# Four attention layers: projections dealt to other PSUM banks, and one moved behind the last transposes of each unit

### Which function is being tuned?

```python
q = (norm(x) @ Wq); k = (norm(kv) @ Wk); v = (norm(kv) @ Wv)      # 16 heads
scores = q @ k.T * scale + mask        # layer 0: + relative positions + segments
                                       # layer 1: keys are x itself, 117 of them
probs = softmax(scores)
out = (probs @ v) @ Wo                 # added to the residual, then feed-forward
```

### What was edited?

The tables of all four layers change. A key (i, part) is a place in the unit; `banks` lists the bank of each successive projection of a kind.

- Layer 0: the output projection W goes from (2, 0) to a new place (7, 1), between the transposes of head 7 and the weighings of heads 6 and 7. K goes from two banks to one, V to banks 2, 1, 2, T and W from bank 1 to bank 0, G from bank 1 to banks 0 and 1 in turn.
- Layers 1 and 2: W goes from (5, 0) and (6, 0) to (7, 1), between the weighings of heads 6 and 7. In layer 2 V and T swap banks.
- Layer 3: V goes from (2, 0) to (7, 1), and to bank 2.
- VectorE's `evacuate_part` now takes the late K of (i, 0) ahead of what belongs to (i, 1).

```diff
--- before.py
+++ after.py
@@ -113,19 +113,19 @@
 WIDE = [(0, CT), (CT, CT), (2 * CT, CT)]
 LAYERS = [
     Layer(0, 64, C, WIDE,
-          {(0, 0): "Q", (0, 1): "V", (1, 1): "TV", (2, 0): "WV", (2, 1): "G", (3, 0): "G", (4, 0): "GK", (4, 1): "G",
-           (5, 0): "GK", (5, 1): "G", (6, 0): "K", (6, 1): "G", (7, 0): "KG"},
-          {"K": [0, 2], "V": [0, 2], "Q": [1], "T": [1], "W": [1], "G": [1]}, {"Q_own": 0, "Q_position": 1, "Q_content": 6, "split": 3}),
+          {(0, 0): "Q", (0, 1): "V", (1, 1): "TV", (2, 0): "V", (2, 1): "G", (3, 0): "G", (4, 0): "GK", (4, 1): "G",
+           (5, 0): "GK", (5, 1): "G", (6, 0): "K", (6, 1): "G", (7, 0): "KG", (7, 1): "W"},
+          {"K": [2], "V": [2, 1, 2], "Q": [1], "T": [0], "W": [0], "G": [0, 1]}, {"Q_own": 0, "Q_position": 1, "Q_content": 6, "split": 3}),
     Layer(1, 64, KEYS1, [(0, KEYS1)],
-          {(0, 0): "Q", (1, 0): "K", (1, 1): "V", (3, 0): "T", (5, 0): "W"},
+          {(0, 0): "Q", (1, 0): "K", (1, 1): "V", (3, 0): "T", (7, 1): "W"},
           {"Q": [0], "V": [0], "W": [1], "K": [1], "T": [1]}, {"Q_sum": 3, "K_sum": 4, "split": 6}),
     Layer(2, 64, C, WIDE,
-          {(0, 0): "Q", (2, 0): "K", (4, 0): "T", (5, 0): "V", (6, 0): "W"},
-          {"Q": [2], "V": [2], "W": [1], "K": [1], "T": [1]},
+          {(0, 0): "Q", (2, 0): "K", (4, 0): "T", (5, 0): "V", (7, 1): "W"},
+          {"Q": [2], "V": [1], "W": [1], "K": [1], "T": [2]},
           {"Q_sum": 3, "K_sum": 4, "Q_hi": 4, "K_hi": 6, "Q_lo": 5, "K_lo": 6, "split": 7}),
     Layer(3, 16, C, WIDE,
-          {(0, 0): "QK", (1, 1): "K", (2, 0): "V", (4, 1): "T", (5, 1): "W"},
-          {"Q": [0], "K": [1, 2], "V": [0, 2], "T": [2], "W": [2]}, {"split": 4}),
+          {(0, 0): "QK", (1, 1): "K", (4, 1): "T", (5, 1): "W", (7, 1): "V"},
+          {"Q": [0], "K": [1, 2], "V": [2], "T": [2], "W": [2]}, {"split": 4}),
 ]
 
 
@@ -708,7 +708,7 @@
 
         def evacuate_part(u, j, par, i, part):
 
-            for m in uses[i, part] + (uses[i, 0] if part else []):
+            for m in (uses[i, 0] if part else []) + uses[i, part]:
                 k = order[m][0]
                 late = n == 0 and k == "K"
                 if runs(AUX_WINDOW[k], u) and late == (m not in uses[i, part]):
```

### What did one profiled run look like?

How to read it: one execution, slowest core, us unless ns; L and a number is a source line. 1 busy time by engine, 2 the same in 40 slices (tenths; PEclk the granted TensorE clock), 3 DMA queues, 4 the chain that set the end, 5 groups by cost and what they waited for, 6 DMA issues and landing times. The chain is left out here.

```text
span 5933.3 us, 129684 instructions
## 1 busy us (share of the span) xinstructions
PE 5175.2 (87%) x38469; PEld 4724.8 (80%) x38469; DVE 3629.4 (61%) x10398; ACT 3678.6 (62%) x9987; POOL 1164.4 (20%) x836
## 2 busy tenths in 40 slices
PE   2889898999999787888887979999999898999999
PEld 1777787777778686777776868888888798888988
DVE  3666666666666564555555657777776665555565
ACT  3566656666666454666664468888888345666665
POOL 0333333333333100111110012222221000000000
PEclk9999999999999897999998989999999899999999
DMA  4333333333333311000001121111111111111111
GB/s 140 102 101 103 101 103 99 102 101 103 102 99 102 119 37 42 15 15 15 16 15 39 45 71 43 41 46 45 41 43 37 38 42 47 41 42 43 42 41 33
DMA packets 286032, 363.51 MB, mean 61 GB/s; under 512 B 93014, under 2 KB 269392, under 8 KB 285904
## 3 DMA queue, kind: packets, MB, share of 16 engines
q1 hardware_dynamic: 285904, 361.88, 21.2%
HBM read 234.25 MB, written 127.56 MB: 61 GB/s over the span
## 5 line engine op out<-in xcount | busy, mean ns | idle before, releaser
L461 PE MATMUL a_ps<-a_values,a_probsT 121*100 121x64 f32 (+2 forms) x10240 | 1208.9, 247 | 202.0 <-ACT a_probsT L879 109.7
L461 PEld LDWEIGHTS a_ps<-a_values,a_probsT 121*100 121x100 f32 (+1 forms) x10240 | 1092.4, 168 | 329.7 <-ACT a_probsT L879 149.1
L765 ACT ACTIVATE a_scores<-a_scores,a_expbias 100x361 f32<-100x361 f32 (+1 forms) x2048 | 1118.1, 548 | 229.5 <-DVE a_recip L669 100.4
L446 PE MATMUL a_ps<-w_ident,a_scores 100*121 100x100 f32 (+1 forms) x5120 | 871.6, 268 | 30.9 <-ACT a_scores L765 29.1
L446 PEld LDWEIGHTS a_ps<-w_ident,a_scores 100*121 100x121 f32 (+1 forms) x5120 | 774.1, 185 | 85.3 <-ACT a_scores L765 63.7
L642 DVE CUSTOM_DVE_ANT_0 a_scores<-a_ps,a_mask 100x361 f32<-100x361 f32 x1024 | 544.9, 532 | 323.6 <-PE a_ps L430 200.1
L941 POOL TENSOR_TENSOR a_src_lo<-a_src,a_src_hi 128x724 fp32r<-128x724 f32 (+1 forms) x128 | 192.0, 1500 | 2182.4 <-ACT a_src_hi L873 2182.3
L879 ACT COPY a_probsT<-a_ps 121x300 f32<-121x300 f32 (+1 forms) x1024 | 375.6, 367 | 349.6 <-PE a_ps L446 340.9
L926 POOL TENSOR_TENSOR a_scores<-a_scores,w_cmask 100x1444 f32<-100x1444 f32 x128 | 386.8, 3022 | 1009.6 <-DMA a_scores<-relpos_skew 1002.1
L663 DVE COPY a_probsT<-a_ps 121x300 f32<-121x300 f32 (+1 forms) x1024 | 423.4, 413 | 194.6 <-PE a_ps L446 191.6
L642 DVE CUSTOM_DVE_ANT_0 a_scores<-a_ps,a_scores 100x361 f32<-100x361 f32 x512 | 272.0, 531 | 372.8 <-POOL a_scores L926 188.0
(11 more groups left out here) (251 smaller groups left out, 12637.0 us busy)
## 6 DMA issues: line engine op xcount, KB each, us to landing
relpos_skew<-a_relpos SPq DMA_DIRECT2D x128, 718.8 KB
a_scores<-relpos_skew SPq DMA_DIRECT2D x128, 564.1 KB
a_src<-in_ctxT SPq DMA_DIRECT2D x96, 361.0 KB, 3.2
a_ctx_v<-in_ctxT SPq DMA_DIRECT2D x64, 361.0 KB, 3.1
attn_out<-a_yout SPq DMA_DIRECT2D x96, 100.0 KB
f_y<-attn_out SPq DMA_DIRECT2D x24, 400.0 KB
x_normT<-f_zT SPq DMA_DIRECT2D x48, 200.0 KB, 3.4
a_queriesT<-x_normT SPq DMA_DIRECT2D x96, 100.0 KB, 2.1
```

Of the source, the lines that this page charges most:

```text
L446: mm = pe.transpose(ptb[i % 2][0:cn, t * T:(t + 1) * T], S[wpar][:, i, c0:c0 + cn], W["ident"][0:T, 0:T])
L461: mm = pe.matmul(out, PT[i % 2][0:cn, t * T:(t + 1) * T], v, start=(t == 0), stop=(t == last))
L765: act.activation(s, s, ACT.Exp, bias=nb[wpar][:, i:i + 1], scale=1.0, accum_out=sums[wpar][:, i:i + 1]).then_inc(probs.sem, 1)
```

### How long did it take before?

| | |
|---|---|
| time, median of 3 | 5927.83 us |
| the profiled execution, its span | 5935.22 us, 5933.3 us |
| TensorE busy, matmuls | 5175.2 us (87%) |
| VectorE, ScalarE busy | 3629.4 us (61%), 3678.6 us (62%) |
| mean granted clock of TensorE | 0.971 |
| layer 0's copy of K by ScalarE (L777), mean | 456 ns |
| exponential of one head (L765), mean over all layers | 548 ns |

### What was predicted before the run?

TensorE was taken to bound all four attention layers, so only its idle time could be won: -110 - 30 - 10 + 30 = -120 us for layers 0 to 3, giving 5812 us, range 5740 to 5890.

### What happened to the run time?

The changed kernel takes 6644.71 us (median of 4, 6622.65 to 6651.12) against 5930.94 us before (median of 4). The profiled execution took 6648.33 us, with a span of 6646.5 us. 120 us less were forecast; 714 us more were measured.

What follows compares the result with a forecast made beforehand.

Steps and rivals of the forecast that it cites:

- the waits that W's new place and the banks would remove: Layer 0: TensorE's waits for the last probsT copy, Q's bank and the scores' single bank would go, 49 + 61 + 65 = 175 us.
- the new ones (64 us): Layer 0: K, left with one bank, waits for ScalarE's copies and VectorE's subtractions; 1 us per unit, 64 us charged.
- -110 us: Layer 0 as a whole: 175 us of removed waits against 64 us of new ones, so 110 us shorter.
- the change could win only idle time: All four attention layers: TensorE bounds them, busy 1683 of 1870 us in layer 0, so only its idle time can be won.
- forecast a gain: Layer 1: 39.5 us of waiting in 51 units for the last probsT copy would be filled by W; 30 us won.
- The prediction charged 30 us: Layer 3: V's scalings delay ScalarE, so the wait for VectorE's first probsT copy grows some 0.5 us per unit, +30 us.
- was to win 10 us: Layer 2: a wait of only 12.3 us for the last probsT copy, of which 10 us were counted as won.
- The strongest bad case of the prediction: K's bank stalls (+154 us in layer 0) and layer 3's doubled wait (+67 us) against 175 + 40 us won: near 5935 us.

### Why was the prediction wrong?

**The cause of the outcome.** The kernel became 714 us slower (5930.94 to 6644.71 us), and 386 us of that come from one wait on SyncE in layer 0. Over the four layers TensorE was idle for 396 us more and busy for 309 us more, the latter at a lower granted clock. SyncE's rows show its DMAs issued in the order of its program, and in each odd unit the store of the attention output, which waits for W, stands ahead of the relative-position stores and loads that the next unit's scores need. With W last in the unit those went out after the unit's end, and TensorE stood for up to 11.5 us in each odd unit, 335.5 us in all. With nothing but that store moved behind them, every wait kept, the kernel took 6258.95 us and layer 0 went from 2236 to 1846 us (1861 us before).

**The step that failed: TensorE's idle time in layer 0 was weighed against TensorE, VectorE and ScalarE only.** The prediction listed the waits that W's new place and the banks would remove (175 us) and the new ones (64 us), and said -110 us. The waits it named did go, those of T (output transposes), G (relative scores) and the last weighing, and K's single bank cost 81 to 85 us for the 64 us charged. What was missing is who else waits for W. SyncE did, and the reading was in the old profile: SyncE's output store waited 144.4 us for VectorE's evacuation of W in 1400 us of layer 0, harmlessly, since it was issued 8.7 us ahead of the next relpos store. It had 8.7 us to lose, and W's result moved by 18.2 us within the unit. The other 9.5 us are nearly the whole stall: the relpos store went out 10.2 us later in the unit, and V stood still for 10.7 us.

**A second step: TensorE's busy time was taken as fixed.** The prediction said that the change could win only idle time, and gave the granted clock no term. 309 of the four layers' 705 us are busy time: 184 us in layer 3, 81 us in layer 0, 45 us in layer 1.

**Layer 0 without the stall: right in kind, too large.** 110 us were forecast, 15 us measured. K's bank came 20 us dearer, and waits of K and V for the context split (48 us) and of G for Q's high half (19 us), which had no term, appeared. W in mid-unit had covered most of them: with W put back there and the new banks kept, the first was 11 us and the second absent, but V waited 70 us for Q's bank and the layer took 1869 us.

**Layer 1: a wait put in the wrong place.** The prediction took TensorE's 39.5 us of waiting for ScalarE's probsT copy as the wait of the last weighing and forecast a gain. The timeline of the kernel before shows it at the weighing of head 1, behind V; the last weighing followed its transposes without a gap:

```profile
2813.84 0.25 PE L446 MATMUL a_ps<-w_ident,a_scores 100*117 100x100 f32 x1
2814.94 0.39 PE L461 MATMUL a_ps<-a_values,a_probsT 117*100 117x64 f32 x2 [0.85 <-ACT a_probsT L879]
...
2819.77 0.27 PE L446 MATMUL a_ps<-w_ident,a_scores 100*117 100x100 f32 x1
2820.18 0.58 PE L461 MATMUL a_ps<-a_values,a_probsT 117*100 117x64 f32 x4
```

So W had nothing to fill there, and had filled something where it was. In the changed kernel, VectorE and then TensorE:

```profile
3211.57 1.14 DVE L533 TENSOR_TENSOR a_queries<-a_rope_cos,a_rope_swapped 64x400 f32<-64x400 f32 x2
3212.74 0.28 DVE L642 CUSTOM_DVE_ANT_0 a_scores<-a_ps,w_mask 100x117 f32<-100x117 f32 x1
...
3212.94 0.26 DVE L663 COPY a_probsT<-a_ps 117x100 f32<-117x100 f32 x1
```

```profile
3213.26 0.39 PE L461 MATMUL a_ps<-a_values,a_probsT 117*100 117x64 f32 x2 [1.29 <-DVE a_probsT L663]
```

The copy of head 4 stands behind the sum of the rotated queries, and W's matmuls had covered that. The layer became 114 us longer: 69 us of idle time and 45 us of slower matmuls (135 us at 1.2 GHz, 18 us before). With W put back into the middle of the unit in this layer alone it took 871 us again, and the kernel 6538.49 us.

**Layer 3: the loss was there, by another mechanism, and six times as large.** The prediction charged 30 us because V at the end of the unit would delay ScalarE. The wait that was to grow did not (59.0 us in 56 units before, 55.2 us in 53 after). The layer still became 180 us longer, all of it matmul time: TensorE ran at 1.2 GHz for 449 us instead of 26 us. One fall of the clock in the changed kernel, 3 us a row, with the same place of the unit before it first:

```profile
6006.00:6009.00 3.00, 1.91 (x19) 1.78 (x19) 2.56 (x9) 1.63 (x6) 0.00 (x0) 1.00 0.56 166
6009.00:6012.00 3.00, 3.00 (x29) 3.00 (x29) 1.91 (x8) 2.18 (x6) 0.42 (x1) 1.00 0.00 0
...
6018.00:6021.00 3.00, 3.00 (x23) 3.00 (x23) 1.37 (x5) 2.71 (x10) 0.00 (x0) 1.00 0.07 25
6021.00:6024.00 3.00, 1.93 (x18) 1.64 (x16) 2.55 (x8) 2.00 (x7) 0.00 (x0) 1.00 0.00 0
6024.00:6027.00 3.00, 3.00 (x20) 2.98 (x19) 1.35 (x5) 1.00 (x3) 0.00 (x0) 0.59 0.00 0
6027.00:6030.00 3.00, 3.00 (x17) 2.98 (x16) 1.23 (x4) 0.83 (x3) 0.00 (x0) 0.50 0.00 0
...
6036.00:6039.00 3.00, 3.00 (x22) 3.00 (x21) 0.00 (x0) 1.07 (x4) 0.00 (x0) 0.63 0.00 0
```

A wait of 1.07 us, then heads without a large projection, and the clock falls to half and stays there until V's matmuls at the unit's end have run. The unit before it had the same matmuls and a wait of 1.09 us, and its clock held: in this layer the clock fell 30 times in 64 units, in every second or third one, and 28 of those times it stayed down for 13.7 us or more. What decides between two such units no run shows. Before the change the same wait was followed, one head later, by V's 12 matmuls; the clock fell 7 times, for 3.4 us each. With V computed a second time at that old place, its result unused, the layer took 1056 us instead of 1178 us although it had more to do: under 1 us at 1.2 GHz, with the wait unchanged (58.5 us in 54). The Trainium skill, "TensorE: Matmul & The Clock Gate", section "A second HAM failure mode: psum-queue depth-cycling", says that short idle times between groups of matmuls can make the clock swing between its levels. In the trace here a gap of 1.1 us does come before the fall. But the three kernels with that gap spent under 1, 26 and 449 us of the layer at the lower level, so the gap alone does not decide it: the matmuls that follow it do too.

**Layer 2** was to win 10 us and lost 36 us, nearly all as idle time. TensorE's wait of the transposes for the exponentials grew from 21.4 us in 900 us to 43.3 us in 950 us, and its wait for ScalarE's copies from 10.9 to 26.4 us, while T's wait of 10.1 us went. No run isolated this, so its cause stays open.

**The range.** The strongest bad case of the prediction ended at 5935 us, as it knew of no engine but the three whose waits it had listed. Had it known only idle time right, 309 us of busy time would still have been outside it.

### What carries over to other kernels?

Before moving a producer later, list everyone who waits for it, the engine that issues DMAs included: a wait that costs nothing can still hold back every later issue of that engine's program. Its slack is the time between the end of that wait and the moment at which the next issue would have been ready anyway, 8.7 us here. Give each TensorE wait its place in the timeline before counting on it; a sum per line mixes eight heads. And a projection in the middle of a thin stretch may be what keeps the clock up, so check the granted clock per stage, not only the idle time.

### What did the runs show of the hardware?

12 more matmuls in each unit of layer 3 made TensorE's busy time 127 us shorter (1113.82 to 986.43 us) and the kernel 115 us faster, by raising the mean granted clock of the layer from 0.81 to 1.00. In layer 0 the long stalls brought 430 us more at 1.2 GHz with them (31 to 461 us), and all of it went with the stalls (32 us); there it added 81 us of busy time to 294 us of idle time.
